# A graph-attention kernel whose VectorE reads the edge weights and the one-hot iota row of layer one from PSUM instead of SBUF

## What was changed

A PSUM bank is taken for layer one. The iota row is copied into it once, and each group's 4 x 8 weights are copied into one of two places in it by a new VectorE instruction with its own semaphore. The four multiplies and the one-hot of a group then have one operand in SBUF and one in PSUM. Layer two is as before.

```diff
-             "added": GROUPS, "leaky": GROUPS, "is_weight": GROUPS, "ready": STEPS, "summed": STEPS, "taken": STEPS}
+             "added": GROUPS, "leaky": GROUPS, "is_weight": GROUPS, "brought": GROUPS, "ready": STEPS, "summed": STEPS, "taken": STEPS}
...
+        ps_k = st.ps("ps_k", [P, 512]) if by_row else None
+        near = ps_k[:, 0:2 * GROUP * heads].rearrange("p (u j h) -> p u j h", u=2, h=heads) if by_row else None
+        iota = ps_k[:, 512 - P:512] if by_row else k["iota"]
...
-                nc.vector.tensor_tensor(hot[:, g % HOTS, :, :], middle(k["iota"][:, :], GROUP),
+                nc.vector.tensor_tensor(hot[:, g % HOTS, :, :], middle(iota[:, :], GROUP),
                                         column(local_of[:, g * GROUP:(g + 1) * GROUP], P), ALU.is_equal)\
...
-                    nc.vector.tensor_tensor(by_head, by_head, column(weight[:, g % 3, j, :], width // heads), ALU.mult)\
+                    nc.vector.tensor_tensor(by_head, by_head, column(near[:, g % 2, j, :], width // heads), ALU.mult)\
                         .then_inc(s["ready"], 1)
...
             nc.vector.memset(zeros[:, :], 0.0).then_inc(s["zeroed"], 1)
+            if by_row:
+                nc.vector.tensor_copy(iota[:, :], k["iota"][:, :])
...
+                if by_row:
+                    nc.vector.tensor_copy(near[:, g % 2, :, :], weight[:, g % 3, :, :]).then_inc(s["brought"], 1)
                 if g + AHEAD < GROUPS:
                     reduce_pieces(g + AHEAD)
+                if by_row:
+                    dve.wait_ge(s["brought"], base["brought"] + g + 1)
                 weigh(g, 0)
```

## What the kernel has to compute

```python
def _gat_layer(x, src, dst, W, b, a, g, beta, N, concat):
    h = x @ W.T + b
    d = W.shape[0]
    s_src = h @ a[:d]
    s_dst = h @ a[d:]
    score = s_src[src] + s_dst[dst]
    e = jnp.exp(-jax.nn.leaky_relu(score, ALPHA))
    h_prime = jax.ops.segment_sum(e[:, None] * h[dst], src, num_segments=N)
    ...
# layer one: 8 heads of 64 features (512 in all); layer two: one head of 256
```

## The kernel as it stood

| what | value |
|---|---|
| time before, median of 3 runs (range) | 7860.45 us (7858.44 to 7873.44) |
| the profiled execution's own time | 7866.1 us |
| its span in the trace | 7864.5 us |
| busy: PE, DVE, ACT, POOL | 5959.2, 4209.8, 2772.7, 3695.2 us |
| layer one's stage, 2000 to 3600 us: gathers begun | 261, 261, 262, 263 in each 400 us |
| same stretch, granted TensorE clock | 0.87, 0.89, 0.88, 0.90 |
| layer two's stage, 4800 to 6800 us: gathers begun | 271, 271, 272, 271, 270 in each 400 us |
| same stretch, granted TensorE clock | 0.71, 0.71, 0.73, 0.72, 0.73 |

### One profiled run, no edit

How to read it: one execution, slowest core, us unless ns; L and a number is a source line. 1 busy time by engine, 2 the same in 40 slices (tenths; PEclk the granted TensorE clock), 3 DMA queues, 4 the chain that set the end, 5 groups by cost and what they waited for, 6 DMA issues and landing times. The chain is left out here.

```text
span 7864.5 us, 106681 instructions
## 1 busy us (share of the span) xinstructions
PE 5959.2 (76%) x21834; PEld 2984.9 (38%) x21834; DVE 4209.8 (54%) x13362; ACT 2772.7 (35%) x6729; POOL 3695.2 (47%) x3421
## 2 busy tenths in 40 slices
PE   5678888858878888888885467666666676669999
PEld 3222222323333333333333344444444444446666
DVE  4679999866666666666667622222222222234443
ACT  2005777524434443444443222222222222223232
POOL 0000000067777777777773466666666666620000
PEclk8658999978888888998896767677777777779999
DMA  2000000057777776777672144444444444430000
GB/s 84 27 0 0 0 0 0 0 158 197 195 198 196 197 197 194 194 198 201 192 199 45 64 109 114 112 114 113 112 114 114 112 114 113 113 51 19 9 19 10
DMA packets 309658, 825.53 MB, mean 105 GB/s; under 512 B 68514, under 2 KB 86024, under 8 KB 309288
## 3 DMA queue, kind: packets, MB, share of 16 engines
q0 software_dynamic: 216480, 677.55, 32.0%
q1 hardware_dynamic: 92808, 143.52, 6.3%
HBM read 794.49 MB, written 26.33 MB: 104 GB/s over the span
## 5 line engine op out<-in xcount | busy, mean ns | idle before, releaser
L945 POOL DMA_INDIRECT heads_rows<-table,shared_node_of x1664 | 1899.2, 1141 | 682.9 <-issue 469.6
L1098 PE MATMUL heads_banks<-heads_rows,heads_hot 128*128 128x512 f32 x3328 | 1961.0, 701 | 112.8 <-DVE heads_rows L991 60.1
L945 POOL DMA_INDIRECT out_rows<-table,shared_node_of x1664 | 1581.1, 950 | 904.5 <-issue 441.4
L1098 PE MATMUL out_banks<-out_rows,out_hot 128*128 128x256 f32 x3328 | 1546.8, 592 | 12.0 <-issue 11.4
L1055 ACT ACTIVATE sums<-heads_banks x1664 | 989.6, 597 | 1511.0 <-PE heads_banks L1098 922.2
L1055 ACT ACTIVATE late_sums<-out_banks x1664 | 616.0, 383 | 1808.0 <-PE out_banks L1098 897.1
L991 DVE TENSOR_TENSOR heads_rows<-heads_rows,heads_weight 128x512 f32<-128x512 f32 x1664 | 1138.6, 685 | 0.0
L973 DVE TENSOR_REDUCE out_score<-out_ps_s 128x4 f32<-128x12 f32 x416 | 71.1, 171 | 1743.9 <-remote 870.8
L1095 PE MATMUL out_banks<-out_zeros 128*128 128x2 bf16 x1664 | 313.1, 188 | 741.7 <-ACT late_sums L1055 586.5
L1098 PEld LDWEIGHTS out_banks<-out_rows,out_hot 128*128 128x128 f32 x3328 | 736.5, 274 | 158.3 <-issue 111.7
L1098 PEld LDWEIGHTS heads_banks<-heads_rows,heads_hot 128*128 128x128 f32 x3328 | 546.9, 207 | 334.9 <-issue 290.4
(11 more groups left out here) (318 smaller groups left out, 7109.3 us busy)
## 6 DMA issues: line engine op xcount, KB each, us to landing
heads_lanes<-lane_rows SPq DMA_DIRECT2D x208, 256.0 KB
out_lanes<-lane_rows SPq DMA_DIRECT2D x208, 256.0 KB
heads_rows<-table,shared_node_of POOLq DMA_INDIRECT x1664
out_rows<-table,shared_node_of POOLq DMA_INDIRECT x1664
table<-proj_rows SPq DMA_DIRECT2D x48, 260.0 KB, 2.0
table<-mid_rows SPq DMA_DIRECT2D x48, 130.0 KB, 2.0
proj_x_raw<-in_x POOLq DMA_DIRECT2D x6, 896.0 KB, 5.7
moe_x_raw<-in_x POOLq DMA_DIRECT2D x7, 768.0 KB, 5.3
```

The lines of the kernel that those rows point to most:

```text
L945: nc.gpsimd.indirect_dma_start(out=rows[:, g % RING, j, :], out_offset=None, in_=table[:, :], in_offset=bass.IndirectOffsetOnAxis(ap=node_ ...
L1098: nc.tensor.matmul(banks[:, bass.ds(info[j], width)], hot[:, g % HOTS, j, :], rows[:, g % RING, j, 0:width], start=False, stop=True, skip_ ...
```

## Measured

Change in run time: +1.2%.

The changed kernel takes 7953.95 us (median of 7 runs, 7947.37 to 7967.87), the kernel before 7863.57 us (8 runs): a ratio of 1.0118, 95% interval 1.0106 to 1.0131. The profiled execution took 7939.82 us, with a span of 7938.2 us, 73.7 us over that of before; the medians differ by 90.4 us. The whole of it lies in layer one's stage: from the start of its first bank copy by ScalarE to that of its last there are 2545.8 us in the trace of before and 2623.8 us now, 78.0 us more, or 6.12 and 6.31 us a group.

What follows compares the result with a forecast made beforehand. GpSimd's gathers were taken to bound layer one's stage, 416 groups at 6.11 us. A group was to take 5.75 us, saving 0.36 us times 416, 150 us, giving 7710 us, range 7610 to 7810.

Steps and rivals of the forecast that it cites:

- The gather shortens to about 0.96 us: Layer one's gather falls from 1141 ns to about 0.96 us, so GpSimd's gathers need 5.04 us a group.
- The copy of the weights costs nothing: Layer one: one added VectorE copy a group, about 0.2 us, hidden because VectorE is about 60% busy.
- A PSUM operand could lengthen VectorE's large instructions: Rival in layer one: five instructions about 0.15 us longer each, time near 7900 us; slower in all had 0.06.
- slower: The outcome that the changed kernel takes longer than before, given a chance of 0.06.
- VectorE's wait for gathered rows is what comes back: Layer one: this wait, 217 us in 2400, is 0.55 us a group, at most some 230 us over the stage.
- Other stalls stay: Layer one: remaining waits, ScalarE's of up to 8.5 us among them, stay, so 0.36 us a group is gained.
- the 0.72 us a group: Layer one: time that faster gathers free on GpSimd in each group, of which 0.36 us was to come back.
- layer two's 5.90 us: Layer two's stage needs 5.90 us a group even with unhindered gathers; given beside the stalls that stay.

## Looking back

### Why the prediction was wrong

**The main cause.** The change made layer one's gathers as fast as was meant, 952 instead of 1141 ns, and TensorE's completions (its signals that a matmul is done, for which ScalarE's copy of a bank and GpSimd's next gathers wait) came late more often for it. In the stage, gaps of over 2.8 us between two bank copies went from 83 to 133, and what they cost beyond a plain step of 1.15 us from 320 to 442 us. That outweighed what faster gathers won, and the stage went from 2545.8 to 2623.8 us. The gaps go with the gathers: with those of layer one left out behind the first six groups, VectorE waiting for a free ring slot in their place, and PSUM operands and copy kept, a group took 4.59 us instead of 6.31 and the kernel 7232.5 us. In kernels with the PSUM operands it is the pace of the gathers that makes the difference: with a 0.36 us memset behind each gather, so that one came each 1.46 instead of 1.25 us, 29 gaps were left and the changed kernel went from 1.18% slower than the kernel before to 0.59% faster (7812.33 us, ratio 0.9941, 0.9923 to 0.9958). With a memset of 0.16 us, which left a gather each 1.26 us, there were 126 gaps and the kernel took 7986.29 us (ratio 1.0154), so the memset as such is not what helps.

**The gather shortens to about 0.96 us because VectorE no longer reads two SBUF tensors: right.** 952 ns measured; with the new tile in SBUF it was 1141 ns again. The Trainium skill, "SBUF — State Buffer", section "Who interferes with whom", says that a VectorE instruction with two SBUF inputs contends with a GpSimd instruction that reads SBUF. By that rule of the Trainium skill the gather, which reads its row numbers from SBUF, should get shorter, and the trace agrees, with 1141 and 952 ns.

**The copy of the weights costs nothing: right.** It takes 183 ns a group, and with the copy kept and its tile in SBUF the kernel took 7869.0 us against 7864.31, a ratio of 1.0006 (0.9997 to 1.0016).

**A PSUM operand could lengthen VectorE's large instructions, the way in which it was to end slower: did not happen.** The prediction priced this at 0.15 us an instruction, which no row gave. The multiply took 679 ns after 685. The kernel did end slower, but not by that way, so the 6% that the prediction gave to "slower" stood on another mechanism.

**VectorE's wait for gathered rows is what comes back: it went, and brought nothing in all.** It was 217 us between 1700 and 4100 us and is off the list of waits. What was won shows in the steps of up to 1.4 us, by 59 us; more was given back.

**"Other stalls stay": this is the step that failed.** The prediction held the kernel's other waits, ScalarE's that end at nothing the profile shows among them, to be the same after the change, and so let half of the 0.72 us a group that faster gathers free come back, 0.36 us. These waits were an effect of the gathers. ScalarE's wait without a releaser in the profile rose from 236.2 to 408.0 us in 2400 us, and without gathers ScalarE never waited over 0.9 us for TensorE in the same stretch. The sign of it stood in the trace of before: layer two's stage, with gathers of 950 ns, matmuls of half the width and little work on VectorE, needed 5.90 us a group. ScalarE's waits without a releaser were 462.8 us of 2000 us there, against 236.2 us of 2400 us in layer one, and TensorE waited for ScalarE (kernel before, 4800 to 6800 us: total us, times, longest us):

```profile
PE out_banks L1095 <- ACT late_sums L1055: 482.4, 181, 4.4
...
ACT late_sums L1055 <- remote: 462.8, 133, 5.3
```

Over layer two's whole stage in that trace, 120 bank copies start over 3.4 us after the one before, where layer one had 83; with gathers as short, layer one came to 133. The prediction read layer two's 5.90 us as a reason to expect a smaller gain, and not as a state that layer one could come into.

**How the late completions go with the gathers, and what is open.** In the changed kernel GpSimd runs until the ring of 24 steps is full. Of the 133 gaps 129 end at the third step of a group; there the copy that ended the gap started 1.13 to 1.89 us (middle half) after the end of GpSimd's last gather, and no gather was running then. In layer two of the kernel before this was so in 112 of 120 gaps, with 1.68 to 1.76 us. That looks as if TensorE's completions were let go once GpSimd has stopped for lack of space. But it is read from the order of events and not tested, and the same order comes about if the completions are late for another reason and GpSimd runs out of space meanwhile. It isn't the whole rule either: a gather was running at the end of 47 of the 83 gaps in layer one of the kernel before, and at 22 of 29 with the slower gathers.

Some causes are ruled out. Plain DMAs from SyncE brought the same bytes at 263 GB/s with 4.57 us a group, so the traffic alone does not do it, and memsets in place of the gathers left 4.60 us, so a busy GpSimd alone does not; both together were not run. The loading of instructions does not go with the gaps: 37 of the 133 hold one of the trace's packets on its two instruction queues, and with these packets moved by 3 to 9 us either way it would be 27 to 46. What of a gather holds TensorE up was not separated: the plain DMAs differ from it in the issuing engine, in the DMA queue and in the order of the rows. Nor was it settled why the kernel before, with a gather each 1.44 us, has 83 gaps, and the changed kernel at 1.46 us has 29; the two differ in whether a gather is stretched by VectorE or followed by a memset.

**TensorE's clock falls with the gaps, but not with them alone.** In the gap shown it goes to its lower level, 1.2 GHz, at 2598.87 us, after TensorE had idled and the late signals had come. The stage has 75 stretches at that level and 83 gaps in the kernel before, 135 and 133 in the changed one, and 77 and 29 with the slower gathers. Together the stretches are 603 us before, 678 us changed, 377 us with slower gathers and 16 us without gathers. The mean granted clock hardly shows the change, 0.87 to 0.90 before and 0.87 to 0.88 changed. What the 75 us more cost was not separated from the gaps.

### What to carry to other kernels

A wait that the profile puts down to no instruction is not a constant: before it is set aside as "stays", ask what else it may hang on, and look for a stage of the same program that already runs in the state that the change brings about. Here layer two did, with unhindered gathers and 5.90 us a group. In this kernel the rate of the gathers was a setting worth trying in both directions: 0.36 us of memset behind each was worth 1.8% to the changed kernel (1.0118 to 0.9941). Whether it would help layer two, with its 120 gaps, or the kernel before was not run.

### What the runs showed of the hardware

- Indirect gathers issued by GpSimd went with late completions of TensorE, in a burst of three increments within 0.1 us in the gap shown, with waits of ScalarE of up to 4.4 us in the changed kernel; plain DMAs issued by SyncE with the same bytes did not (no wait over 0.9 us).
- Behind each gather GpSimd rests 0.30 us, and a memset of 157 ns fits into that rest: the gathers came each 1.26 instead of 1.25 us.
- VectorE's bf16 one-hot instruction for the scores took longer beside GpSimd's memsets: 397 ns in the changed kernel and 497 ns with a 128x290 memset behind each gather; 348 ns without gathers and 813 ns with 128x1300 memsets back to back in their place.
